# Constant matrix products in TensorE's waits and GpSimd work moved out of two stretches, in an eight-core ViT tower

## What was changed

A new function issues products of a constant 128 x 128 f32 matrix with itself into columns of a PSUM bank that nobody reads. Seven places call it, with 5, 9, three times 5, 8, 3, 10 and 12 products. GpSimd's adds from the 6th on wait for the second cut of the second norm; its four multiplications of the stream wait for both copies of image 0's maxima; `prepare` is split in three and called after the reciprocals number 2, 3 and 4 (images 0 and 1). The product with cos stays in its PSUM bank, and the sum is taken in two halves, each from PSUM and SBUF; PE's next plain product waits for that sum.

```diff
+REST_AT = 5
+        PREPARE_AT = {2: 2, 3: 0, 4: 1}
...
+def turn_over(nc, bank, square, times):
+    for _ in range(times):
+        nc.tensor.matmul(bank[:, 384:512], square, square, start=True, stop=True)
...
+                pe.wait_ge(placed, B - 1)
+                turn_over(nc, S[0][:, 1, :], centre, 5)
                 sums(pe, B // TILES_ - 1, 0)
...
                 for r in range(B + 1):
+                    if r == HALF + 2:
+                        pe.wait_ge(y_added, r - 1)
+                        turn_over(nc, S[1][:, 1, :], centre, 9)
...
                 for i in range(NXP):
                     pool.wait_ge(normed[1], i + 1)
                     pool.wait_ge(w_fours, i // TILES_ + 1)
+                    if i == REST_AT:
+                        pool.wait_ge(split[1], 8)
...
                         if i >= 1:
-                            pe.wait_ge(cos_done, n - 1)
+                            pe.wait_ge(sum_done, n - 1)
...
                     last.then_inc(v_turned, 1)
+                    if i + 1 < BO:
+                        if i >= 1:
+                            pe.wait_ge(v_ready, i)
+                        turn_over(nc, vtp[1 - k], cst["ident"][:], 5)
...
-                    act.wait_ge(sum_done, i + 1)
+                    act.wait_ge(sum_done, 2 * i + 2)
...
+                    def add_turned(h):
+                        dve.wait_ge(cos_done, 2 * i + h + 1)
+                        dve.wait_ge(sin_done, 2 * i + h + 1)
+                        nc.vector.tensor_tensor(qc_h[h], qs_h[h], plain[h][0:NQK, :, 0:CH], ALU.add).then_inc(sum_done, 1)
                     for h in range(2):
+                        n, in_bank = 2 * i + h, plain[h][0:NQK, :, 0:CH]
                         dve.wait_ge(plain_ready, n + 1)
-                        nc.vector.tensor_tensor(qc_h, plain[h][0:NQK, :, 0:CH], cos_h, ALU.mult).then_inc(cos_done, 1)
+                        nc.vector.tensor_tensor(in_bank, in_bank, cos_h[h], ALU.mult).then_inc(cos_done, 1)
+                        if h == 1:
+                            add_turned(0)
                         dve.wait_ge(turned_ready, n + 1)
...
-                    nc.vector.tensor_tensor(qc[k][:], qc[k][:], qs[k][:], ALU.add).then_inc(sum_done, 1)
+                    add_turned(1)
...
-                pool.wait_ge(h_normed, BO - 1)
+                pool.wait_ge(nm_copied, 2)
                 for i in range(BO):
...
-                E["prepare"](pool)
...
                 def before():
-                    pe.wait_ge(cos_done, 2 * BO)
+                    pe.wait_ge(sum_done, 2 * BO)
...
+                    pe.wait_ge(v_ready, BO - 1)
+                    turn_over(nc, av[0], cst["ident"][:], 8)
                     pe.wait_ge(stacks_in[0], S_IN)
                     for q in range(2):
                         for n in range(DONE[q - 1] if q else 0, DONE[q]):
                             top_unit(n, 0, 0, first_mp)
+                        if q == 1:
+                            pe.wait_ge(v_ready, BO)
+                        turn_over(nc, av[q], cst["ident"][:], (3, 10)[q])
                         turn(av[q], 0, q)
+                    pe.wait_ge(nm_copied, 1)
+                    turn_over(nc, av[0], cst["ident"][:], 12)
...
                             nc.gpsimd.tensor_tensor(yn[x], rec[x], lden[x], op=ALU.mult).then_inc(y_normed, 1)
+                            if NTC * i + q in PREPARE_AT:
+                                E["prepare"](pool, PREPARE_AT[NTC * i + q])
```

More of the change, by code:

```diff
@@ L1041, in expert_weights, with prepare @@
              (w2[:].rearrange("p t m -> p (t m)"), A["ex_w2"])]
-    def prepare(pool):
-        pool.wait_ge(ex_in, 16 * len(loads))
-        nc.gpsimd.tensor_copy(spread[:], plain[:]).then_inc(scaled, 1)
-        pool.wait_ge(scaled, 1)
-        for m in range(2):
+    def prepare(pool, m):
+        if m == 2:
+            pool.wait_ge(ex_in, 16 * len(loads))
+            nc.gpsimd.tensor_copy(spread[:], plain[:]).then_inc(scaled, 1)
+        else:
             nc.gpsimd.tensor_scalar(ws[m][:], ws[m][:], ln2[:, 0:1], None, ALU.mult).then_inc(scaled, 1)
-            pool.wait_ge(scaled, 2 + m)
     return {"hu": hu, "h4": h4, "ws": ws, "w2": w2, "spread": spread, "ln2": ln2,
@@ L1545, in _ @@
                         dve.wait_ge(p3_done, i - 1)
+                    qc_h, qs_h, cos_h, sin_h = ([x[:, HP * h:HP * h + HP].rearrange("p (c n) -> p c n", c=2) for h in range(2)]
+                                                for x in (qc[k], qs[k], cos, sin))
+                    def add_turned(h):
+                        dve.wait_ge(cos_done, 2 * i + h + 1)
+                        dve.wait_ge(sin_done, 2 * i + h + 1)
+                        nc.vector.tensor_tensor(qc_h[h], qs_h[h], plain[h][0:NQK, :, 0:CH], ALU.add).then_inc(sum_done, 1)
                     for h in range(2):
-                        n, s = 2 * i + h, slice(HP * h, HP * h + HP)
-                        qc_h, qs_h, cos_h, sin_h = (x[:, s].rearrange("p (c n) -> p c n", c=2) for x in (qc[k], qs[k], cos, sin))
+                        n, in_bank = 2 * i + h, plain[h][0:NQK, :, 0:CH]
                         dve.wait_ge(plain_ready, n + 1)
-                        nc.vector.tensor_tensor(qc_h, plain[h][0:NQK, :, 0:CH], cos_h, ALU.mult).then_inc(cos_done, 1)
+                        nc.vector.tensor_tensor(in_bank, in_bank, cos_h[h], ALU.mult).then_inc(cos_done, 1)
+                        if h == 1:
+                            add_turned(0)
                         dve.wait_ge(turned_ready, n + 1)
-                        nc.vector.tensor_tensor(qs_h, turned[0:NQK, :, 0:CH], sin_h, ALU.mult).then_inc(sin_done, 1)
-                    dve.wait_ge(cos_done, 2 * i + 2)
-                    dve.wait_ge(sin_done, 2 * i + 2)
-                    nc.vector.tensor_tensor(qc[k][:], qc[k][:], qs[k][:], ALU.add).then_inc(sum_done, 1)
+                        nc.vector.tensor_tensor(qs_h[h], turned[0:NQK, :, 0:CH], sin_h[h], ALU.mult).then_inc(sin_done, 1)
+                    add_turned(1)
                     if i + 2 < BO:
```

## What the kernel has to compute

```
a layer norm: (x - mean) / sqrt(var + eps), ahead of each of the four
q = q * cos + rotate_half(q) * sin            # the rotation in the last block
att = softmax(where(causal, q @ k.T / 4, -1e30))
```

## The kernel as it stood

| what | us |
|---|---|
| time, median of 3 runs | 771.17 (765.59 to 772.15) |
| the profiled execution's own time | 775.54 |
| its span on the slowest core (core 3) | 773.5 |
| spans of the eight cores | 756.8 to 773.5 |
| PE, DVE, ACT, POOL busy on core 3 | 669.3, 539.9, 399.1, 136.4 |

### Its profile

How to read it: one execution, slowest core, us unless ns; L and a number is a source line. 1 busy time by engine, 2 the same in 40 slices (tenths; PEclk the granted TensorE clock), 3 DMA queues, 4 the chain that set the end, 5 groups by cost and what they waited for, 6 DMA issues and landing times. The chain is left out here.

```text
span 773.5 us, 20426 instructions; the slowest of 8 cores (756.8 to 773.5 us)
## 1 busy us (share of the span) xinstructions
PE 669.3 (87%) x8600; PEld 372.0 (48%) x8600; DVE 539.9 (70%) x1020; ACT 399.1 (52%) x683; POOL 136.4 (18%) x118
## 2 busy tenths in 40 slices
PE   3777898789999998998775998999899789899997
PEld 2323543347776554455552444454444355555553
DVE  1465777766689844556885887888723669988886
ACT  1444344328888787676443465554465453333332
POOL 0000454730000000004747111211132100000000
PEclk9977998979999999999975999999976799999999
DMA  5440000000025422000692040400000000000000
GB/s 157 160 147 1 1 3 1 2 1 3 3 64 160 158 58 69 1 3 5 194 142 50 12 54 1 63 2 2 1 1 1 2 2 3 15 3 16 3 16 15
DMA packets 17994, 30.79 MB, mean 40 GB/s; under 512 B 6144, under 2 KB 7968, under 8 KB 16992
## 3 DMA queue, kind: packets, MB, share of 16 engines
q1 hardware_dynamic: 17328, 28.44, 14.8%
q10 hardware_dynamic: 576, 1.05, 0.4%
HBM read 25.87 MB, written 3.55 MB: 38 GB/s over the span
## 5 line engine op out<-in xcount | busy, mean ns | idle before, releaser
L1781 DVE TENSOR_REDUCE mx<-pair 114x1 f32<-114x456 f32 (+3 forms) x188 | 108.1, 608 | 35.2 <-PE pair L1604 16.7
L1762 ACT ACTIVATE prob<-pair 128x684 f32<-128x684 f32 (+5 forms) x144 | 82.9, 597 | 66.7 <-PE pair L1653 44.1
L784 ACT ACTIVATE shared<-front_ps,b 128x514 f32<-128x514 f32 x128 | 82.8, 687 | 41.2 <-issue 20.7
L1971 ACT ACTIVATE V<-pair 128x514 f32<-128x514 f32 x88 | 52.8, 600 | 94.7 <-PE pair L1885 94.7
L1885 PE MATMUL pair<-HN,ex_w 64*64 64x257 f32 x1408 | 99.5, 396 | 1.7 <-DVE ex_hu L2002 1.2
L1601 PE MATMUL pair<-k_stack,q_stack 96*114 96x456 bf16 (+3 forms) x240 | 75.6, 352 | 10.9 <-DVE mx L1781 5.8
L602 PE MATMUL front_ps<-XN,w 64*64 64x257 f32 x1024 | 75.8, 393 | 2.5 <-DVE XN L377 1.3
L2002 DVE TENSOR_TENSOR ex_hu<-V,pair 128x514 f32<-128x514 f32 x88 | 60.6, 688 | 13.9 <-PE pair L1885 8.6
L1885 PEld LDWEIGHTS pair<-HN,ex_w 64*64 64x64 f32 x1408 | 47.2, 135 | 44.3 <-DVE ex_hu L2002 30.6
L1650 PE MATMUL pair<-q_stack,k_stack 98*128 98x342 bf16 (+8 forms) x288 | 61.9, 288 | 7.4 <-DMA q_stack<-nmT 3.1
L2014 DVE TENSOR_TENSOR ex_hu<-ex_hu,pair 128x514 f32<-128x514 f32 x88 | 60.8, 691 | 6.0 <-PE pair L1885 3.2
(11 more groups left out here) (243 smaller groups left out, 1235.3 us busy)
## 6 DMA issues: line engine op xcount, KB each, us to landing
V<-sel_rows SPq DMA_DIRECT2D x64, 128.5 KB, 3.5
XN<-in_patches SPq DMA_DIRECT2D x16, 393.5 KB
q_stack<-parts_d SPq DMA_DIRECT2D x24, 128.5 KB, 4.7
parts_d<-part SPq DMA_DIRECT2D x12, 192.8 KB, 7.8
k_stack<-parts_d SPq DMA_DIRECT2D x24, 64.2 KB, 4.9
ex_w<-in_ex_w SPq DMA_DIRECT2D x2, 704.0 KB, 6.6
out<-ex_out ACTq DMA_DIRECT2D x4, 257.0 KB, 2.7
XN<-in_pick SPq DMA_DIRECT2D x1, 1024.0 KB, 8.2
```

Of the source, the lines that this page charges most:

```text
L784: nc.scalar.activation(gelu_out[:, i % 2, m, q, :, :], S[(4 * i + k) % 2][:, :, 0:CH], ACT.Gelu_apprx_tanh, bias=b1[:, m:m + 1]).then_inc( ...
L1762: nc.scalar.activation(prob[(u // 2) % 3][0:m, 2 * kv:2 * kv + 2, 0:w], ps[n % 2][0:m, :, 0:w], ACT.Exp, scale=0.25).then_inc(expd, 1)
L1781: nc.vector.tensor_reduce(out, places[(NU * x + n) % len(places)][0:TB, 0:nh * w].rearrange("p (h n) -> p h n", h=nh), axis=AX.X, op=ALU.m ...
L1971: nc.scalar.activation(sl[n % 2][:], gp[:, :, 0:CH], ACT.Silu).then_inc(silu_done, 1)
```

## Timing with the edit

Change in run time: -0.8%.

The time after is 765.96 us, median of 15 runs, beside 772.37 us before in as many. The ratio is 0.992, 95% interval 0.9895 to 0.9946: 0.5 to 1.1% faster. The forecast was 762.6 us, its own range 758 to 768 us. The profiled execution took 767.01 us, with a span of 765.0 us on core 1, the slowest.

The account below looks back on a forecast made before the run. Bound by clock dents after PE waits for other engines, and short DVE operations slowed beside GpSimd. 1.4 + 1.6 + 4.1 + 1.5 = 8.6 us off the 771.2 us median gives 762.6 us, own range 758 to 768 us.

Parts of the forecast that it names:

- Part a: Five products at the embedding's end: cost nothing, keep the gate stage's clock up, gain 1.4 us, ends 0 and 2.7.
- Part b: Nine products in PE's wait for the first root: hidden there, clock held behind it, gain 1.6 us, ends -1.4 and 2.0.
- Part c: GpSimd's adds held until the second norm's second cut: faster cut, clock held, gain 4.1 us, ends 2.6 and 4.6.
- Part d: Image 0's maxima and attention start: 2.5 us gained from the clock, 0.5 us lost, net 1.5 us, ends -3.7 and 3.7.
- The price of a turn-over: One constant product: 0.26 us at the higher clock, 0.52 us at the lower, at most 1.2 us with weight loads uncovered.
- slower rival: Products outlast their waits at the lower clock, loads uncovered: slower from 0.47 us each, 781.5 us at 0.86 us; chance 0.10.
- signs of being wrong: Products over 0.4 us, gate or attention product waiting for PE, cut above 4 us, parts' store several microseconds earlier.
- The rest: Split sum, cos product in PSUM, products after transposes, GpSimd's stream multiplications and `prepare`: all hidden, 0 us.
- a join caught once more: Join meeting a `prepare` multiplication: loses 2.6 us; by the skill's rule 3.9 us, making the forecast 766.5 us.
- rival that only GpSimd's part works: Products too sparse to hold the clock, only GpSimd's part gains: 4.1 - 0.5 = 3.6 us, 767.6 us; chance 0.22.
- everything holds: Rival: all four parts reach their upper ends, 2.7, 2.0, 4.6 and 3.7, together 13.0 us: 758.2 us; chance 0.16.

Follow-up runs that it names:

- experiment 9: Changed kernel with the cast moved, ten products added before image 0's attention, the twelve cut to ten, eight added in the gate stage: 757.79 us, ratio 0.9822.
- Experiments 4: Changed kernel with no constant product at all, all waits and the GpSimd and DVE changes kept: 767.06 us, ratio 0.9918.
- 6: Kernel before the change, with only GpSimd's adds from the 6th on waiting for the second cut: 763.87 us, ratio 0.99.
- Experiment 12: Changed kernel with the sum taken whole in SBUF as before; only two of six times, 764.98 and 766.49 us, are comparable, no ratio.
- experiments 3: Changed kernel without the twelve products ahead of image 0's attention and without their wait for the first copy: 766.42 us, ratio 0.9914.
- experiment 7: Kernel before the change, with only the nine products in the wait for the first root: 769.28 us, ratio 0.9947.
- experiment 2: Changed kernel with all of `prepare`, a cast and two multiplications, in one block behind GpSimd's four stream multiplications: 762.33 us, ratio 0.9887.
- experiment 1: Changed kernel with only the cast of `prepare` moved, to right behind GpSimd's four stream multiplications: 761.2 us, ratio 0.9872.

## Looking back

### Why the prediction came out as it did

- **Part a**, 1.4 us: half of the gate stage's loss, as the cores were split. The pair of traces shows 0.5 us, seven kernels against six 1.1 us. The size is about right. The place is only half right: about half of the gain lies in the wait itself, ahead of the gate stage, and much of the loss comes from two waits behind the five, as experiment 9 shows.
- **Part b**, 1.6 us: 1.8 us, alone and together. The nine ended in their wait, as worked out.
- **Part c**, 4.1 us: 4.3 us in the two stretches, alone and together. Experiments 4 and 6 agree that it needs no products. A further 0.7 us in the feed-forward layer may go with it: stretch 5 is 144.6 to 145.3 us in the four kernels without it and 143.7 to 144.7 us in those with it. Whether it does, and why, is open. Experiment 12 is left out: its feed-forward layer took 3 us longer, and on all eight cores its granted clock stood at 0.81 for 18 to 28 us of it, a value that is neither of the two levels and that no other trace here holds.
- **Part d**, 1.5 us net: -1.3 + 2.8 = 1.5 us. That the net agrees is luck, as the terms were off against each other: the later start was taken as 0.5 us. It is 2.0 us for the twelve at the price between the two clocks (4.83 us for twelve, 0.40 us each, on core 0), less 0.7 us from the negation, which I had put at nothing as core 3 showed; on cores like core 0 the second copy did wait for it. That the stores stand behind it all is as forecast.
- **The price of a turn-over**, 0.26 us: 0.25 us at 1.00, and 0.46 us for the ten of experiment 9 on core 0 after its wait, below the 0.52 us taken for the lower clock. The slower rival's turning point of 0.47 us was not reached. But two of the prediction's own signs of being wrong did come: the twelve took over 0.4 us each on five of eight cores (0.40 to 0.46 us), and image 0's first product waited for PE itself behind them. Both belong to part d's cost, which was set too low.
- **The rest, 0**: this step failed. I wrote that the pieces of `prepare` come when "`ORDER` has the joins of image 2 just done: 0", and kept 2.6 us for a join caught once more. One was caught, on every core, and not by a multiplication but by the cast, which I had not weighed. It cost 2.8 us: 1.0 us of DVE, for which PE waited (1.71 us instead of 0.69 us), and on six cores the lower clock behind it. Moving the cast alone gives all of it back.

The forecast's gain was 8.6 us; less the 2.8 us of `prepare` it is 5.8 us, and the stretches show 5.9 us. The missed term is the whole difference but for what cancels between part a and the feed-forward layer, and that these cancel is luck.

In the Trainium skill, SBUF — State Buffer, Who interferes with whom, the loser of the shared ports stands still for the other's whole instruction. With it the prediction named 766.5 us for a caught join, close to the 766.0 us measured by luck: it stood for 3.9 us of a multiplication, where it was 1.0 us of a cast and the clock behind it. The trace agrees with the rule for the cast, which held the join's step to its end. The negation's 2.77 us, which the prediction took as agreeing, was not the length of one instruction; the last section has the rows.

The time is nearer to the 767.6 us of the rival that only GpSimd's part works than to the forecast, and GpSimd's adds alone (0.99) are by the time no slower than the whole change (0.992). The rival falls by the stretches of experiments 3 and 4 and by stretch and time of experiment 7: the products do shorten their stretches, and much of that is spent on the cast and on image 0's later start. That everything holds fell with `prepare` and with the starts after a long wait.

### What to carry to other kernels

A long GpSimd operation should be placed by the times of DVE's short SBUF operations that PE waits for, not by the list order: look in the trace for a stretch in which DVE reads from PSUM only, and put it there. Constant products paid in a wait of fixed length, as the nine did, which left 0.99 us of 4.13 us; a wait that varies from 0.4 to 7 us was not held on every core by any number tried here, and what was issued after such a wait often ran slowly and came late. Read the stretch, over all cores, and not the time alone, when the parts are of one or two microseconds.

### What the runs showed of the hardware

- The join's last step reads two operands from SBUF. Issued 0.20 us after the cast's start, it ended 0.02 us after the cast's end on core 1, and within 0.03 us of it on all eight: 1.18 us instead of 0.16 us. The step ahead of it, a cast with one operand, took its 0.17 us beside the same GpSimd operation. In the Trainium skill, SBUF — State Buffer, Who interferes with whom, a DVE instruction with two inputs in SBUF is said to contend with a GpSimd instruction that reads SBUF; here the trace agrees, to 0.02 us.
- One operand did not protect every step. The negation reads one operand from SBUF too, and in the kernel before it was held on core 3 from 409.20 to 411.97 us. It began inside GpSimd's third multiplication of the stream, which took 1.27 us, and outlasted that one, the fourth and the cast behind them, which ended at 411.94 us; on core 0 it took 3.38 us and ended 0.03 us after the first multiplication of `prepare`. Which steps with one operand are held is open. Core 3, the cast:

```profile
410.58 1.36 POOL L1046 CAST ex_spread<-ex_spread_plain 128x1408 bf16<-128x1408 f32 x1
```

- A stall of 1.0 us on DVE became 2.8 us, as PE's wait of 1.71 us was followed by 1.2 GHz on six of eight cores. With a wait of 0.69 us at the same place the clock stayed at 2.4 GHz on all of the image (1.00).
- The same products, issued after waits of 0.39, 3.59 and 4.91 us, took 0.25, 0.40 and 0.46 us each. The length of the wait alone does not set that price: after 3.27 us (experiment 2, core 3) the twelve took 0.25 us each, at a granted clock of 1.00, and after 1.73 us (experiment 1, core 1) 0.46 us, at 0.50. The rows, in this order:

```profile
401.35 2.94 PE L102 MATMUL pair<-ident 128*128 128x128 f32 x24 [3.27 <-ACT nmT L1761]
```
```profile
397.52 5.49 PE L102 MATMUL pair<-ident 128*128 128x128 f32 x24 [1.73 <-ACT nmT L1760]
```
